# A state-space stage rebuilt: the carried state scaled ahead of its product, high spreads on ScalarE, convolutions first

## The chip, the cores and the metric

The kernel runs on one core of a Trainium2 chip. A core has TensorE (matrix products, 128 by 128, with weight loads of their own), VectorE, ScalarE (functions from loaded tables, copies), GpSimd and SyncE, which here issues DMAs. The metric is the device time of one execution in microseconds.

## The reference, cut to what matters

`x` is 2048 tokens by 512, f32. Four layers follow one another, each on the layer norm of `x` and added to it: attention, a feed-forward layer, a state-space layer (`_L0_attn_b_ref`) and the feed-forward layer again. The change lies in the third:

```python
zxbcdt = jnp.einsum('bld,di->bli', hidden_states, W_in)
# split into gate (1024), xBC (1056), dt (16); xBC = silu(conv over 4 tokens); x, Bm, Cm from xBC
dt = jax.nn.softplus(dt + dt_bias)
dA = jnp.exp(dt * A)
def step(h, inp):
    h = h * dA_t[:, :, None, None] + (dt_t[:, :, None] * x_t)[..., None] * B_t[:, None, None, :]
    y = jnp.einsum('bhpn,bn->bhp', h, C_t)
y = (y + D_skip * x) * silu(gate)
y = y * jax.lax.rsqrt(mean(y * y) + EPS) * norm_w
return jnp.einsum('bld,do->blo', y, W_out)
```

There are 16 heads of 64 columns, with 16 states each, B and C shared by the heads.

## The kernel before, in words

`build_program` runs `build_qkv`, `build_attention`, `build_ffn`, `build_ssm` and `build_ffn`. Only `build_ssm` is touched (some 1028 to 1620 us of the span). It takes the tokens in `BLOCKS` = 4 blocks of 512, each of `J` = 4 chunks of 128 tokens. Each engine has a program of its own, written out by hand with semaphores, and loops over the blocks; so the order of every engine is the order of the calls in its loop. Products in f32 are made from a high and a low part (`u_hi`, `u_lo`, `w_hi`, `w_lo`), three matmuls for one; a matmul of plain f32 stands in the trace as two records.

For each block:

- `convolved(b, n)`, n = 0 to 8: TensorE projects 128 columns of u (12 matmuls of 512 columns) into one of two banks `proj`; ScalarE copies that to `line` (`fill`), VectorE mixes four taps into `mixed` (`convolve`), ScalarE takes the SiLU (`silu`), TensorE turns it to token rows (`rows`, L1917), ScalarE stores them to `x_tok` or `bc_tok` (`store_tok`). Convolution 0 carries B, C and dt; `step_logs` and `logs` make `la`, the logarithm of the decay per token and head, from it, split into `la_hi` and `la_lo`.
- `gate_half(b, q, half)`: 12 matmuls, the gate of chunk q; `open_gate` on ScalarE takes its SiLU into `gate`.
- For each chunk q, in four parts p of four heads: the logarithms are multiplied with a triangle `upto` into `spread` (high part by GpSimd, in chunk 0 by VectorE; low part by GpSimd, L1493); `segment` multiplies both with `beyond_r` into a bank `seg`; ScalarE takes the exponential into `mix` (L1634); VectorE multiplies it with the masked product of C and B (L1801); `from_chunk` (L2019) multiplies it with `dtx`, which is x times dt (L1789), into `inside`: what the chunk gives to itself.
- `from_state` (L2005) multiplies C with the carried state into `across`; VectorE then scales each head by its decay and adds it to `y` (L1812, 16 small operations a chunk). `y` begins as x times D (`skip`, on GpSimd), takes `inside` (L1825) and the gate, and TensorE turns it (`turn_y`, L1934), ScalarE makes `y_hi` (L1544), VectorE `y_lo` (L1681). `project` (L1956) makes the output, two halves of 12 matmuls, and `add_out` adds it.
- `to_state` (L2029) multiplies B with `tail_x` (dtx times the decay to the chunk's end, GpSimd), VectorE decays the state (L1820) and adds to it (L1834). `decays` makes the sums behind these decays, three matmuls, and ScalarE their exponentials.

On TensorE the gate of chunk q and the projection of chunk q - 1 stand between the segments and the products of chunk q, so a block runs: nine convolutions, gate of chunk 0, then the chunks with a gate and a projection in each. The last `turn_y` and projection of a block stand in the next one, behind its first convolutions. `order`, a list of the uses of the two `proj` banks, says which use must have been read before a bank is written again.

## Time and profile before

| | us |
|---|---|
| median of 3 runs | 1892.42 |
| lowest and highest | 1888.05, 1894.23 |
| the profiled execution, its own time | 1890.12 |
| its span | 1888.4 |
| TensorE busy | 1700.3 (90%) |
| VectorE busy | 1333.1 (71%) |
| ScalarE busy | 1013.9 (54%) |
| GpSimd busy | 557.4 (30%) |
| TensorE's mean granted clock, share of full | 0.956 |

Times in the profile are microseconds from the span's start. PE is TensorE, PEld its weight loads, DVE VectorE, ACT ScalarE and POOL GpSimd; a line such as L1981 is that of the kernel printed above. A timeline row has the start, the duration, the engine and line, the operation with output and inputs, its shape and the number of merged instructions, and in brackets the idle time before it with what ended it. Busy times of merged matmuls overlap, so the difference of two starts says what a piece costs.

### The profile page before, as it was taken

How to read it: one execution, taken by the hardware profiler on the slowest of the kernel's cores; microseconds unless marked ns; L12 is line 12 of the kernel's file. 1: busy time of each engine (PE TensorE's matmuls, PEld its weight loads, DVE VectorE, ACT ScalarE, POOL GpSimd, SP SyncE). 2: the span in 40 equal slices, each digit the busy share in tenths (PEclk: the TensorE clock that was granted, in tenths of full speed). 3: DMA queues.
4: the chain of work that ended last, by engine and by line, in shares of the span. 5: the costliest groups of instructions: out<-in, count | busy, mean ns of one | idle time of the engine just before them, and what ended most of it. 6: DMA issues, size and time to landing. Idle time of an engine off the chain costs nothing. (4 is left out here: it accounts for less than half of the span.)

```text
span 1888.4 us, 24997 instructions
## 1 busy us (share of the span) xinstructions
PE 1700.3 (90%) x8648; PEld 1152.9 (61%) x8648; DVE 1333.1 (71%) x1595; ACT 1013.9 (54%) x1474; POOL 557.4 (30%) x372
## 2 busy tenths in 40 slices
PE   6978999999999998899997589889889888799998
PEld 5743333444444444688886467667767666688886
DVE  5869999999999997343344787787787778243343
ACT  4568998899889874432222643443443533442221
POOL 5652211110001110540111456146056065450110
PEclk9989999999999999899998789989989989899999
DMA  3872221223311300520111400100100100521110
GB/s 108 227 226 61 55 75 46 52 58 105 79 35 52 73 7 29 175 90 26 67 67 55 142 1 23 45 0 22 45 0 22 45 6 22 166 76 67 67 45 23
DMA packets 62200, 122.04 MB, mean 65 GB/s; under 512 B 10896, under 2 KB 11024, under 8 KB 61968
## 3 DMA queue, kind: packets, MB, share of 16 engines
q1 hardware_dynamic: 62096, 120.73, 21.3%
q8 instruction: 56, 0.92, 0.2%
q14 instruction: 48, 0.39, 0.1%
HBM read 93.19 MB, written 27.39 MB: 64 GB/s over the span
## 5 line engine op out<-in xcount | busy, mean ns | idle before, releaser
L691 DVE TENSOR_TENSOR at_sums<-at_sums,at_probs 128x2048 f32<-128x2048 f32 x224 | 540.7, 2414 | 23.4 <-ACT at_probs L657 1.7
L657 ACT ACTIVATE at_probs<-at_lg 128x1024 f32<-128x1024 f32 x431 | 419.5, 1037 | 52.9 <-PE at_lg L773 46.0
L773 PE MATMUL at_lg<-q_stack,k_stack 128*128 128x512 f32 x1024 | 306.9, 418 | 37.3 <-ACT at_probs L657 25.8
L773 PEld LDWEIGHTS at_lg<-q_stack,k_stack 128*128 128x128 f32 x1024 | 176.0, 190 | 212.1 <-ACT at_probs L657 145.6
L1136 PE MATMUL f_gu_ps<-f_u_hi,f_gu_hi 128*128 128x512 f32 x704 | 280.6, 399 | 7.1 <-ACT f_gu_hi L1014 4.1
L1136 PE MATMUL f_gu_ps<-f_u_lo,f_gu_hi 128*128 128x512 f32 x704 | 280.5, 398 | 0.0
L784 PE MATMUL at_pv<-at_probs,v_all 128*32 128x512 f32 x2048 | 246.0, 598 | 0.0
L1075 DVE SCALAR_TENSOR_TENSOR f_h<-f_gu_ps,f_scale,f_act_g 128x512 f32<-128x512 f32 x88 | 66.0, 750 | 204.4 <-ACT f_act_g L1023 204.2
L606 POOL TENSOR_TENSOR at_enc<-at_pv_sb,at_inverse 128x512 f32<-128x512 f32 x15 | 42.5, 2836 | 465.6 <-DMA at_inverse<-den_inverse 465.6
L1023 ACT ACTIVATE f_act_g<-f_gu_ps,f_scale 128x512 f32<-128x512 f32 x88 | 60.6, 689 | 209.1 <-PE f_gu_ps L1136 209.1
L1136 PEld LDWEIGHTS f_gu_ps<-f_u_hi,f_gu_hi 128*128 128x128 f32 x704 | 133.9, 190 | 40.5 <-issue 5.9
L1136 PEld LDWEIGHTS f_gu_ps<-f_u_lo,f_gu_hi 128*128 128x128 f32 x704 | 133.7, 190 | 32.5
L1153 PE MATMUL f_acc<-f_dn_hi,f_h_hi 128*128 128x512 f32 x352 | 139.5, 396 | 0.0
L1153 PE MATMUL f_acc<-f_dn_hi,f_h_lo 128*128 128x512 f32 x352 | 139.2, 395 | 0.0
L1493 POOL TENSOR_TENSOR ss_spread_lo<-ss_upto,ss_la_lo 128x512 fp32r<-128x512 f32 x64 | 89.2, 1393 | 144.6 <-PE ss_seg L1981 78.1
L784 PEld LDWEIGHTS at_pv<-at_probs,v_all 128*32 128x32 f32 x2048 | 53.5, 109 | 123.3 <-issue 89.4
L1079 DVE TENSOR_TENSOR f_h_lo<-f_h,f_h_hi 128x512 fp32r<-128x512 f32 x88 | 66.3, 754 | 87.0 <-ACT f_h_hi L1028 87.0
L1028 ACT ACTIVATE f_h_hi<-f_h 128x512 fp32r<-128x512 f32 x88 | 55.7, 633 | 121.5 <-PE f_acc L1153 75.1
L1634 ACT ACTIVATE ss_mix<-ss_seg 128x512 f32<-128x512 f32 x64 | 36.8, 598 | 143.4 <-PE ss_inside L2019 90.7
L1801 DVE TENSOR_TENSOR ss_mix<-ss_mix,ss_cb 128x512 f32<-128x512 f32 x64 | 98.8, 1588 | 5.5 <-ACT ss_mix L1634 5.5
L1713 DVE SCALAR_TENSOR_TENSOR ss_mixed<-ss_line,ss_conv,ss_mixed 128x512 f32<-128x512 f32 x108 | 87.5, 810 | 2.6
L1493 POOL TENSOR_TENSOR ss_spread_hi<-ss_upto,ss_la_hi 128x512 fp32r<-128x512 f32 x48 | 62.2, 1297 | 78.8 <-PE ss_seg L1981 78.8
(222 smaller groups left out, 3058.3 us busy)
## 6 DMA issues: line engine op xcount, KB each, us to landing
q_stack<-qk_turned SPq DMA_DIRECT2D x64, 256.0 KB, 5.9
stage<-w_ffn SPq DMA_DIRECT2D x11, 768.0 KB, 7.7
f_stage<-w_ffn SPq DMA_DIRECT2D x11, 512.0 KB, 3.6
qk_turned<-qkv_rot_hi SPq DMA_DIRECT2D x4, 1280.0 KB, 5.0
qk_turned<-qkv_rot_lo SPq DMA_DIRECT2D x4, 1280.0 KB, 8.8
stage<-w_ffn SPq DMA_DIRECT2D x9, 512.0 KB, 3.7
qkv_x<-x SPq DMA_DIRECT2D x16, 256.0 KB, 4.8
k_stack<-qk_turned SPq DMA_DIRECT2D x16, 256.0 KB, 5.6
```

The lines of the kernel that those rows point to most:

```text
L657: act.activation(wide, lg[:, low:high + 1, :].rearrange("p h t -> p (h t)"), ACT.Exp, scale=SCALE).then_inc(exp_done, 1)
L691: dve.tensor_tensor(acc[:, :], first, probs[:, k % RING, :], ALU.add).then_inc(added, 1)
L773: last = pe.matmul(lg[:, bank, :], k_stack[:, u % KV_HEADS, s * P:(s + 1) * P], q_stack[u % 2][:, 2 * half + h, :], start=True, stop=True)
L784: last = pe.matmul(pv[h * HEAD:(h + 1) * HEAD, :], v_all[:, s, g * HEAD:(g + 1) * HEAD], probs[:, k % RING, h * BLOCK:(h + 1) * BLOCK], st ...
L1023: act.activation(act_g[:, :], gu_ps[:, slot(i), 0, :], ACT.Silu, scale=scale[:, 0, i:i + 1]).then_inc(silu_done, 1)
L1075: dve.scalar_tensor_tensor(out=h[:, :], in0=gu_ps[:, slot(i), 1, :], scalar=scale[:, 1, i:i + 1], in1=act_g[:, :], op0=ALU.mult, op1=ALU.m ...
L1079: dve.tensor_tensor(h_lo[:, i % 2, :], h[:, :], h_hi[:, i % 2, :].bitcast(F32), ALU.subtract).then_inc(h_split, 1)
L1136: last = pe.matmul(gu_ps[:, slot(i), half, :], w[:, i, k, cols], v[:, k, :], start=(parts == "hi" and k == 0 and n == 0), stop=(parts == ( ...
L1153: last = pe.matmul(acc[:, j, :], a[:, i % 2, cols], w[:, i, :], start=(i == 0 and n == 0), stop=(i == I_TILES - 1 and n == len(terms) - 1))
L1493: last = pool.tensor_tensor(dst[:, :, :], upto[:, :].unsqueeze(1).to_broadcast([P, PART, P]), log[:, q, p * PART:(p + 1) * PART].bitcast(F ...
L1713: ins = dve.scalar_tensor_tensor(out=dst[:, :], in0=src[:, k:k + BLOCK], scalar=conv_sb[:, n, k:k + 1], in1=dst[:, :], op0=ALU.mult, op1=A ...
L1801: dve.tensor_tensor(part, part, cb[:, q, :].unsqueeze(1).to_broadcast([P, PART, P]), ALU.mult).then_inc(mix_made, 1)
```

## The change

The blocks, chunks and heads stay. What differs:

- **The state's share.** The 16 small operations that scaled `across` are gone. Instead `grow_sums` (TensorE, 16 matmuls of 32 by 128 per chunk, plain f32) makes the running sums of the decay for all heads, `growth` (ScalarE) their exponentials and `weigh_c` (VectorE) multiplies C with them. `from_state` then is 16 matmuls of 64 columns, one for each head, that add to what `from_chunk` left in `inside`. The state's own decay is the last column of the same exponentials.
- **To the state.** The decay to the chunk's end is multiplied with B (`weigh_b`, 128 by 512) and not with `dtx` (`tail_x`, 128 by 1024), so `to_state` is 16 matmuls of 64 columns.
- **High spreads.** All on ScalarE (`spread_high`), four copies of 128 columns with a scale for each head.
- **Order.** Gate rows (0,0) and (1,0), (0,1) and (1,1) stand between the convolutions, `rows` of n - 1 right behind convolution n from n = 2 on, the other four gate halves between the last rows and the segments of chunk 0. The chunks have no gate; the projection of q - 1 stands in chunk q behind `from_state`. Chunk 3's `turn_y` stands at the block's end, behind the projection of chunk 2.
- **Buffers.** `line`, `mixed` and `mix` share one tile `work`, and `y` is `x_tok` itself, scaled in place. The gate has four rows, one per chunk. The banks `across` become `to_add` and `grow`. The order of the weight pieces follows the new order of use.

**TensorE, in the chunk loop behind a chunk's third segment.** `ss_x_tok` is `y` after the change, `ss_dt` stands for `la`, `ss_to_add` and `ss_grow` are the new banks. Before:

```order
L1981 MATMUL ss_seg<-ss_spread_hi,ss_beyond_r 128x512
L1981 MATMUL ss_seg<-ss_spread_lo,ss_beyond_r 128x512
L1934 MATMUL ss_inside<-ident,ss_y 128x128 x8
L2005 MATMUL ss_across<-ss_state,ss_c_rows 128x256 x2
L2004 ISA
L2005 MATMUL ss_across<-ss_state,ss_c_rows 128x256
L2004 REGISTER_ALU
L2005 MATMUL ss_across<-ss_state,ss_c_rows 128x256
L1972 REGISTER_ALU
L1978 REGISTER_ALU
L1981 MATMUL ss_seg<-ss_spread_hi,ss_beyond_r 128x512
L1981 MATMUL ss_seg<-ss_spread_lo,ss_beyond_r 128x512
```

After:

```order
L2039 MATMUL ss_seg<-ss_spread_hi,ss_beyond_r 128x512
L2039 MATMUL ss_seg<-ss_spread_lo,ss_beyond_r 128x512
L1995 MATMUL ss_inside<-ident,ss_x_tok 128x128 x8
L2106 ISA
L2112 MATMUL ss_to_add<-ss_dtx,ss_tail_b 32x64 x16
L2052 MATMUL ss_grow<-ss_upto,ss_dt 32x128 x16
L2031 REGISTER_ALU
L2036 REGISTER_ALU
L2039 MATMUL ss_seg<-ss_spread_hi,ss_beyond_r 128x512
L2039 MATMUL ss_seg<-ss_spread_lo,ss_beyond_r 128x512
```

`from_state` stood between `turn_y` and the fourth segment, with the projection's two halves behind that; now `to_state` and `grow_sums`, 16 narrow matmuls each, stand there, and the next `from_chunk` follows the fourth segment directly.

**ScalarE, in the chunk loop behind the second exponential.** Before:

```order
L1634 ACTIVATE ss_mix<-ss_seg 128x512
L1549 ACTIVATE ss_gate,ss_ssq<-ss_y 128x1024
L1598 ISA
L1601 ACT_TABLE_LOAD
L1601 ACTIVATE ss_gate<-ss_proj 128x512
L1598 REGISTER_ALU
L1601 ACTIVATE ss_gate<-ss_proj 128x512
L1544 ACTIVATE ss_y_hi<-ss_inside 128x1024
L1630 REGISTER_ALU
```

After (`ss_work` is `mix`):

```order
L1637 ACTIVATE ss_work<-ss_seg 128x512
L1621 REGISTER_ALU
L1624 ACTIVATE ss_spread_hi<-ss_upto,ss_la_hi 128x128 x4
L1637 ACTIVATE ss_work<-ss_seg 128x512
L1561 ACTIVATE ss_gate,ss_ssq<-ss_x_tok 128x1024
L1621 REGISTER_ALU
L1624 ACTIVATE ss_spread_hi<-ss_upto,ss_la_hi 128x128 x4
L1637 ACTIVATE ss_work<-ss_seg 128x512
L1556 ACTIVATE ss_y_hi<-ss_inside 128x1024
L1642 REGISTER_ALU
L1647 ACTIVATE ss_growing<-ss_grow 128x512
L1631 REGISTER_ALU
```

The gate's two SiLUs with their table load are gone from the chunk, the square stands in the chunk still, and four copies for the high spread stand ahead of each exponential; `y_hi` comes behind the third exponential.

**GpSimd, at the start of a block's chunk 0.** Before:

```order
L1493 TENSOR_TENSOR ss_spread_lo<-ss_upto,ss_la_lo 128x512
L1490 REGISTER_ALU
L1493 TENSOR_TENSOR ss_spread_lo<-ss_upto,ss_la_lo 128x512
L1490 REGISTER_ALU
L1493 TENSOR_TENSOR ss_spread_lo<-ss_upto,ss_la_lo 128x512
L1490 REGISTER_ALU
L1493 TENSOR_TENSOR ss_spread_lo<-ss_upto,ss_la_lo 128x512
L1500 ISA
L1504 ISA
L1505 TENSOR_TENSOR ss_y<-ss_x_tok,ss_heads 128x1024
```

After:

```order
L1489 TENSOR_TENSOR ss_spread_lo<-ss_upto,ss_la_lo 128x512
L1488 REGISTER_ALU
L1489 TENSOR_TENSOR ss_spread_lo<-ss_upto,ss_la_lo 128x512
L1496 ISA
L1497 REGISTER_ALU
L1498 TENSOR_TENSOR ss_tail_b<-ss_bc_tok,ss_tail_decay 128x512
L1488 REGISTER_ALU
L1489 TENSOR_TENSOR ss_spread_lo<-ss_upto,ss_la_lo 128x512
L1488 REGISTER_ALU
L1489 TENSOR_TENSOR ss_spread_lo<-ss_upto,ss_la_lo 128x512
```

`weigh_b` (`ss_tail_b`) of chunk 0 moved ahead of the low spreads of its parts 2 and 3, and `skip`, here 128 by 1024, stayed behind them.

```diff
+    gates = [(0, 0), (1, 0), (0, 1), (1, 1), (2, 0), (2, 1), (3, 0), (3, 1)]
+    gates_before_last = gates.index((3, 0))
+    order = [("conv", 0), ("out", -1), ("conv", 1), ("conv", 2), ("gate", 0, 0), ("conv", 3), ("cb", 0),
+             ("conv", 4), ("conv", 5), ("gate", 1, 0), ("conv", 6), ("conv", 7), ("gate", 0, 1), ("conv", 8),
+             ("gate", 1, 1), ("gate", 2, 0), ("gate", 2, 1), ("gate", 3, 0), ("gate", 3, 1),
+             ("out", 0), ("out", 1), None, ("turn", 0), ("out", 2)]
...
     def _(pool):
...
+        def weigh_b(b, q):
+            pool.wait_ge(state_done, J * b + q + PRIME)
+            pool.wait_ge(decay_made, b + 1 + PRIME)
+            pool.tensor_tensor(
+                tail_b[:, :, :], bc_tok[:, q, B_ROW:B_ROW + 32].unsqueeze(1).to_broadcast([P, SSM_HEADS, 32]),
+                tail_decay[:, q * SSM_HEADS:(q + 1) * SSM_HEADS].unsqueeze(2).to_broadcast(
+                    [P, SSM_HEADS, 32]), ALU.mult).then_inc(tail_b_made, 1)
...
         with pool.Fori(0, BLOCKS) as b:
-            with pool.If(b > 0):
-                gate_rms(b - 1, J - 1)
             pool.wait_ge(la_made, b + 1)
+            spread_low(b, 0, 0)
+            spread_low(b, 0, 1)
+            weigh_b(b, 0)
+            spread_low(b, 0, 2)
+            spread_low(b, 0, 3)
+            skip(b, 0)
             for q in range(J):
...
+                if q < J - 1:
+                    spread_low(b, q + 1, 0)
+                    spread_low(b, q + 1, 1)
+                    if q == 2:
+                        pool.wait_ge(veps_made, b + 1)
+                        pool.tensor_tensor(rstd[:, :], veps[:, :], neg_half[:, 0:J],
+                                           ALU.pow).then_inc(rstd_made, 1)
+                    spread_low(b, q + 1, 2)
+                    weigh_b(b, q + 1)
+                    spread_low(b, q + 1, 3)
+                    skip(b, q + 1)
+                gate_rms(b, q)
...
     def _(act):
...
+        def spread_high(b, q, p):
+            act.wait_ge(la_made, b + 1)
+            act.wait_ge(seg_done, J * PARTS * b + PARTS * q + p + PRIME)
+            for k in range(PART):
+                h = p * PART + k
+                last = act.activation(spread[0][:, k, :], upto[:, :], ACT.Copy,
+                                      scale=la_hi[:, q, h:h + 1].bitcast(F32))
...
+        def growth(b, q):
+            act.wait_ge(grow_done, J * b + q + 1)
+            if q == 0:
+                act.wait_ge(w_split, len(pieces))
+            act.wait_ge(grown_c_made, J * b + q + PRIME)
+            act.wait_ge(state_decayed, J * b + q + PRIME)
+            act.activation(grown[:, :, :].rearrange("p h t -> p (h t)"), grow[:, :],
+                           ACT.Exp).then_inc(grow_exp, 1)
+        def tail_decays(b):
+            act.wait_ge(sums_done, b + 1)
+            act.wait_ge(tail_b_made, J * b + PRIME)
+            act.activation(tail_decay[:, :], inside[:, 0:J * SSM_HEADS], ACT.Exp).then_inc(decay_made, 1)
...
+            steps = [(fill, 0), (silu, 0), (fill, 1), (store_tok, 0), (step_logs, 0),
+                     (silu, 1), (fill, 2), (open_gate, (0, 0)), (store_tok, 1), (fill, 3), (silu, 2),
+                     (store_tok, 2), (fill, 4), (silu, 3), (store_tok, 3), (fill, 5), (silu, 4),
+                     (open_gate, (1, 0)), (store_tok, 4), (fill, 6), (silu, 5), (store_tok, 5),
+                     (fill, 7), (silu, 6), (open_gate, (0, 1)), (store_tok, 6), (fill, 8), (silu, 7),
+                     (open_gate, (1, 1)), (store_tok, 7)]
...
+            spread_high(b, 0, 0)
+            silu(b, 8)
+            open_gate(b, (2, 0))
+            spread_high(b, 0, 1)
+            store_tok(b, 8)
+            open_gate(b, (2, 1))
+            seg_to_mix(b, 0, 0)
+            spread_high(b, 0, 2)
+            tail_decays(b)
+            seg_to_mix(b, 0, 1)
+            growth(b, 0)
+            seg_to_mix(b, 0, 2)
+            spread_high(b, 0, 3)
+            seg_to_mix(b, 0, 3)
+            open_gate(b, (3, 0))
+            open_gate(b, (3, 1))
+            for q in range(J - 1):
+                spread_high(b, q + 1, 0)
+                spread_high(b, q + 1, 1)
+                seg_to_mix(b, q + 1, 0)
+                spread_high(b, q + 1, 2)
+                seg_to_mix(b, q + 1, 1)
+                square_y(b, q)
+                spread_high(b, q + 1, 3)
+                seg_to_mix(b, q + 1, 2)
+                high_y(b, q)
+                growth(b, q + 1)
+                seg_to_mix(b, q + 1, 3)
...
     def _(dve):
...
-            for h in range(SSM_HEADS):
-                cols = slice(h * SSM_HEAD, (h + 1) * SSM_HEAD)
-                i = q * SSM_HEADS + h
-                last = dve.scalar_tensor_tensor(out=y[:, cols], in0=across[:, cols],
-                                                scalar=decay[:, 0, i:i + 1], in1=y[:, cols],
-                                                op0=ALU.mult, op1=ALU.add)
...
+            dve.tensor_tensor(grown_c[:, :, :], grown[:, :, :],
+                              c_rows[:, q * P:(q + 1) * P].unsqueeze(1).to_broadcast([P, PART, P]),
+                              ALU.mult).then_inc(grown_c_made, 1)
...
+            weigh_mix(b, 0, 0)
+            scale_x(b, 0)
+            weigh_mix(b, 0, 1)
+            weigh_mix(b, 0, 2)
+            weigh_c(b, 0)
+            weigh_mix(b, 0, 3)
             for q in range(J):
-                chunk(b, q)
+                if q < J - 1:
+                    weigh_mix(b, q + 1, 0)
+                gated_y(b, q)
+                if q < J - 1:
+                    weigh_mix(b, q + 1, 1)
+                    weigh_mix(b, q + 1, 2)
+                    gate_eps(b, q)
+                    y_low(b, q)
+                    next_state(b, q)
+                    scale_x(b, q + 1)
+                    weigh_c(b, q + 1)
+                    weigh_mix(b, q + 1, 3)
+                else:
+                    next_state(b, q)
+                    with dve.If(b < BLOCKS - 1):
+                        low_u(b + 1)
+                    gate_eps(b, q)
+                    y_low(b, q)
+                if q:
...
     def _(pe):
...
+        def grow_sums(b, q):
+            pe.wait_ge(la_made, b + 1)
+            if q == 0:
+                pe.wait_ge(u_split, J * (b + 1) + PRIME)
+            pe.wait_ge(grow_exp, J * b + q + PRIME)
+            for k in range(PART):
+                for g in range(GROUPS):
+                    h = PART * g + k
+                    last = pe.matmul(grow[32 * g:32 * g + 32, k * P:(k + 1) * P],
+                                     la[:, q, h:h + 1].to_broadcast([P, 32]), upto[:, :],
+                                     start=True, stop=True, tile_position=(0, 32 * g))
+            last.then_inc(grow_done, 1)
...
+            for pair in range(2):
+                for k in range(PART):
+                    for n, g in enumerate((pair, pair + 2)):
+                        rows = slice(32 * g, 32 * g + 32)
+                        h = PART * g + k
+                        if pair and k == 0:
+                            pe.wait_ge(across_half, 2 * c + n + 1)
+                        last = pe.matmul(inside[:, h * SSM_HEAD:(h + 1) * SSM_HEAD], grown_c[rows, k, :],
+                                         state[rows, k * SSM_HEAD:(k + 1) * SSM_HEAD],
+                                         start=False, stop=(pair == 1 and k == PART - 1),
+                                         tile_position=(32 * g, 0))
...
+            for k in range(PART):
+                for g in range(GROUPS):
+                    h = PART * g + k
+                    last = pe.matmul(to_add[32 * g:32 * g + 32, k * SSM_HEAD:(k + 1) * SSM_HEAD],
+                                     tail_b[:, h, :], dtx[:, h * SSM_HEAD:(h + 1) * SSM_HEAD],
+                                     start=True, stop=True, tile_position=(0, 32 * g))
             last.then_inc(state_done, 1)
...
-            for n in range(3, CONV_TILES):
-                convolved(b, n)
-                if n == 4:
-                    products(b)
-                rows(b, n - 2)
             gate_half(b, 0, 0)
-            rows(b, CONV_TILES - 2)
+            rows(b, 1)
+            convolved(b, 3)
+            products(b)
+            rows(b, 2)
+            convolved(b, 4)
+            rows(b, 3)
+            convolved(b, 5)
+            gate_half(b, 1, 0)
+            rows(b, 4)
+            convolved(b, 6)
+            rows(b, 5)
+            convolved(b, 7)
+            gate_half(b, 0, 1)
+            rows(b, 6)
+            convolved(b, 8)
+            gate_half(b, 1, 1)
+            rows(b, 7)
             segment(b, 0, 0)
-            gate_half(b, 0, 1)
-            rows(b, CONV_TILES - 1)
+            decays(b)
+            gate_half(b, 2, 0)
+            rows(b, 8)
             segment(b, 0, 1)
-            from_state(b, 0)
-            decays(b)
+            gate_half(b, 2, 1)
+            grow_sums(b, 0)
+            gate_half(b, 3, 0)
             segment(b, 0, 2)
-            gate_half(b, 1, 0)
+            gate_half(b, 3, 1)
...
+            for q in range(J - 1):
+                from_chunk(b, q)
+                segment(b, q + 1, 0)
                 from_state(b, q)
-                segment(b, q, 3)
-                project(b, q - 1, ("out", q - 1), 0)
-                project(b, q - 1, ("out", q - 1), 1)
+                segment(b, q + 1, 1)
+                if q:
+                    project(b, q - 1, ("out", q - 1), 0)
+                segment(b, q + 1, 2)
+                if q:
+                    project(b, q - 1, ("out", q - 1), 1)
+                turn_y(b, q)
+                to_state(b, q)
+                grow_sums(b, q + 1)
+                segment(b, q + 1, 3)
             from_chunk(b, J - 1)
+            from_state(b, J - 1)
+            to_state(b, J - 1)
             with pe.If(b < BLOCKS - 1):
                 turn_u(b + 1)
-            to_state(b, J - 1)
-        turn_y(BLOCKS - 1, J - 1)
+            project(b, J - 2, ("out", J - 2), 0)
+            project(b, J - 2, ("out", J - 2), 1)
+            turn_y(b, J - 1)
         for half in range(2):
             project(BLOCKS, J - 1, ("out", -1), half)
```

## Rows read from the trace of the kernel before

**Rows 1.** Windows: us, then busy (count) of PE, PEld, DVE, ACT, POOL, clock, DMA

```profile
1201.50:1338.20 136.70, 122.78 (x623) 94.64 (x624) 105.58 (x201) 58.94 (x92) 58.53 (x41) 0.94 0.07 23
1265.30:1291.00 25.70, 25.04 (x129) 19.15 (x128) 18.18 (x37) 12.21 (x17) 17.88 (x13) 0.95 0.07 21
```

**Rows 2.** TensorE's timeline, landmarks: start, duration, line, operation, count, [idle before, releaser]

```profile
1039.81 0.77 PE L1903 MATMUL ss_proj<-ss_u_hi,ss_w_hi 128*128 128x512 f32 x1 [2.74 <-POOL ss_w_lo L1473]
...
1198.19 0.47 PE L1903 MATMUL ss_proj<-ss_u_hi,ss_w_hi 128*128 128x512 f32 x1 [1.49 <-DVE ss_u_lo L1721]
...
1227.38 0.63 PE L1917 MATMUL ss_seg<-ident,ss_mixed 128*128 128x128 f32 x4 [1.63 <-ACT ss_mixed L1560]
...
1253.58 1.00 PE L2019 MATMUL ss_inside<-ss_dtx,ss_mix 128*128 128x64 f32 x8
...
1279.97 3.68 PE L2019 MATMUL ss_inside<-ss_dtx,ss_mix 128*128 128x64 f32 x32
...
1325.86 3.68 PE L2019 MATMUL ss_inside<-ss_dtx,ss_mix 128*128 128x64 f32 x32
...
1334.84 0.47 PE L1903 MATMUL ss_proj<-ss_u_hi,ss_w_hi 128*128 128x512 f32 x1 [1.54 <-DVE ss_u_lo L1721]
```

**Rows 3.** The same timeline, the pieces of chunk 1

```profile
1283.45 0.48 PE L1981 MATMUL ss_seg<-ss_spread_hi,ss_beyond_r 128*128 128x512 f32 x1
...
1284.00 0.39 PE L1927 MATMUL ss_proj<-ss_w_hi,ss_u_hi 128*128 128x512 f32 x1
...
1286.88 0.64 PE L2029 MATMUL ss_across<-ss_tail_x,ss_bc_tok 128*32 128x256 f32 x8
...
1290.83 1.03 PE L1934 MATMUL ss_inside<-ident,ss_y 128*128 128x128 f32 x8
1291.79 1.53 PE L2005 MATMUL ss_across<-ss_state,ss_c_rows 32*128 32x256 f32 x8
```

**Rows 4.** Groups by line, whole span: busy us, mean ns, then idle before

```profile
L784 PE MATMUL at_pv<-at_probs,v_all 128*32 128x512 f32 x2048 | 246.0, 598 | 0.0
...
L1812 DVE SCALAR_TENSOR_TENSOR ss_y<-ss_across,ss_decay,ss_y 128x64 f32<-128x64 f32 x256 | 50.4, 270 | 0.0
...
L1634 ACT ACT_TABLE_LOAD x16 | 20.5, 1283 | 0.3
...
L241 ACT ACTIVATE v_all<-qkv_proj 128x128 f32<-128x128 f32 x16 | 4.4, 278 | 0.0
```

**Rows 5.** Timeline of TensorE's weight loads, `from_state` of chunk 0

```profile
1247.35 0.30 PEld L2005 LDWEIGHTS ss_across<-ss_state,ss_c_rows 32*128 32x128 f32 x4 [0.36 <-issue]
...
1248.10 0.38 PEld L2005 LDWEIGHTS ss_across<-ss_state,ss_c_rows 32*128 32x128 f32 x4 [0.45 <-PE ss_across L2005]
```

**Rows 6.** ScalarE's timeline, SiLU of convolution 3 in blocks 0 and 1

```profile
1082.83 0.63 ACT L1560 ACTIVATE ss_mixed<-ss_mixed 128x512 f32<-128x512 f32 x1 [2.83 <-DVE ss_mixed L1713]
...
1226.60 0.63 ACT L1560 ACTIVATE ss_mixed<-ss_mixed 128x512 f32<-128x512 f32 x1 [3.98 <-DVE ss_mixed L1713]
```

**Rows 7.** Timelines of VectorE and ScalarE, the path of y

```profile
1271.90 1.23 DVE L1681 TENSOR_TENSOR ss_y_lo<-ss_inside,ss_y_hi 128x1024 fp32r<-128x1024 f32 x1 [2.36 <-ACT ss_y_hi L1544]
...
1291.90 1.02 ACT L1544 ACTIVATE ss_y_hi<-ss_inside 128x1024 fp32r<-128x1024 f32 x1 [0.74 <-PE ss_inside L1934]
...
1308.94 1.22 DVE L1825 TENSOR_TENSOR ss_y<-ss_y,ss_inside 128x1024 f32<-128x1024 f32 x1 [2.15 <-PE ss_inside L2019]
```

**Rows 8.** Timelines of GpSimd and VectorE, two operations on the state

```profile
1305.46 1.04 POOL L1493 TENSOR_TENSOR ss_spread_hi<-ss_upto,ss_la_hi 128x512 fp32r<-128x512 f32 x1 [2.73 <-PE ss_seg L1981]
...
1305.62 1.16 DVE L1820 TENSOR_TENSOR ss_state<-ss_state,ss_state_decay 128x256 f32<-128x256 f32 x1
...
1312.91 0.42 DVE L1834 TENSOR_TENSOR ss_state<-ss_state,ss_across 128x256 f32<-128x256 f32 x1 [1.30 <-PE ss_across L2029]
```

**Rows 9.** Windows of two stretches of low clock, columns as in Rows 1

```profile
1257.20:1260.60 3.40, 3.27 (x17) 3.24 (x17) 3.40 (x13) 0.00 (x0) 2.42 (x2) 0.58 0.00 0
...
1296.50:1299.50 3.00, 2.98 (x7) 2.42 (x8) 3.00 (x2) 0.00 (x0) 3.00 (x3) 0.50 0.00 0
```

347 lines of the change are left out of this document (128 added, 219 removed).

## The prediction

> **What bounds the kernel now.** The change touches only the state-space stage, so I read the views that split it by time. The windows first [rows 1]: in one steady block (512 tokens) of 136.7 us TensorE is busy 122.8, VectorE 105.6, GpSimd 58.5 and ScalarE 58.9; between 1265.3 and 1291.0 it is 25.0 of 25.7. So TensorE is the engine next to its limit, VectorE is second, and the other two wait. Then TensorE's timeline. It gives the landmarks of block 1 [rows 2]: first convolution 1198.19, transposes of convolution 3 at 1227.38, `from_chunk` of chunk 0, 1 and 3 at 1253.58, 1279.97 and 1325.86, next block 1334.84. The block is 136.65 us, made of 55.4 (convolutions), 26.4 (chunk 0), 45.9 (chunks 1 and 2) and 9.0 (tail). Start to start, TensorE's pieces cost [rows 2, 3]: `from_chunk` 3.5 (1279.97 to 1283.45), a segment 0.55, 12 matmuls of 512 columns (a convolution, half a gate row, half a projection) 2.88, `to_state` 0.64, `turn_y` 0.96, `from_state` 1.53. With 9 convolutions, 8 gate halves and 8 projection halves at 2.8, 9 transposes at 0.36, 16 segments at 0.5, the four-per-block pieces above, and about 3.5 for the sums, products and transposes of u, TensorE has some 111 us of work at the 2.4 GHz level. The other 26 are waits and slow clock.
>
> **What the change removes.** On VectorE: 16 small multiply-adds per chunk, 50.4 us for 256 and so 3.15 a chunk [rows 4], and four high spreads per block. On GpSimd: 12 high spreads per block and half of the tail weighting. On ScalarE: 4 table loads of 1.28 per block [rows 4], by the order of both programs. None of these stands on TensorE. VectorE's gain is real, about 14 us of a block, but TensorE is busier than VectorE, so it pays only where TensorE waits for VectorE.
>
> **What it adds to TensorE.** (a) `grow_sums`, 16 matmuls per chunk of 32 by 128, each in two passes, so 32 records. (b) `to_state` becomes 16 matmuls of 64 columns in place of 4 of 256. (c) `from_state` becomes 16 matmuls (32 records) of 64 columns in place of 4 of 256. The trace has no such shapes, so bounds: `from_chunk` runs 32 records of 64 columns in 3.5, 0.109 each, bound by its full-width weight loads; that is the upper end for each. The lower end is concurrency of tiles. The weight loads of two row groups in `from_state` go at 4 in 0.30, with one wait of 0.45 for a half [rows 5]: 32 at about 0.05 plus the wait is 2.2. The column-tiled matmuls of attention take 0.12 each of busy time while one lasts 0.598 [rows 4], so four or more overlap; `to_state` in 0.64 lets eight overlap. Lower ends are 0.6 for (b) and 1.0 for (a). I take 2.4 for `from_state` (its own row group pattern is kept), 1.2 for `to_state` and 1.5 for `grow_sums`, near the tiled rows and above them for the number of instructions. Per block: 4 x (0.87 + 0.56 + 1.5) less 0.5 for the sums dropped, +11.2, to 122 us of work; by the ends +6 (4 x (0.67 + 0 + 1.0) - 0.5) and +35 (4 x (2.4 + 2.9 + 3.5) - 0.5).
> On the price of narrow matmuls the Trainium skill, "TensorEngine Tiling (Array Packing)", section "Instruction Overhead", gives about 60 cycles for each, however few its columns; as an estimate, at 2.4 GHz that is 25 ns, 0.8 for 32 records. By it `to_state` would be 0.8, `grow_sums` 1.0 and `from_state` 2.2, 4 us of work less per block, of which only `from_state`'s 0.2 per chunk lies on the path of the walk below: 1962 in place of 1965. The trace shows the tiled rows at that price only for wider matmuls.
>
> **What it moves.** I walk block 1 in the new order, by durations of rows. ScalarE's high spread is four instructions of 128 columns: its copies of 128 columns take 0.278 [rows 4], four of them 1.11, so 1.15 a spread.
> Convolutions: until convolution 3 is mixed the work is the same in amount (one gate half in place of convolution 5), so its SiLU starts at 28.4 after the block's start as now [rows 2, 6]. From there `rows` of n-1 stands right behind convolution n, and gates lie between: rows 3 at 29.2, convolution 5 to 32.4, gate to 35.2, convolution 6 to 38.4, 1.4 wait for a SiLU, convolution 7, gate, convolution 8 to 49.0, gate to 51.8, rows 7 to 52.2. Then ScalarE sets the pace: gate SiLU, copy, spread put segment (0,0) at 54.4 (2.2 idle), and again at 60.2 for (0,1) (1.7 idle). Segment (0,2) waits for GpSimd: its low spread stands behind `weigh_b`, which waits for the tail decays, which on ScalarE stand behind the SiLU of gate (2,1), a table load, an exp and a spread: 70.0 (2.2 idle). Last gate and segment: `from_chunk` of chunk 0 at 73.8. Before: 55.4, but with 5 gate halves fewer (14.0), so 4.4 worse.
> Chunk 0: `from_chunk` 3.5, segment to 4.5, `from_state` to 6.9, segment (1,2) behind spread, table load, exp, spread at 9.4; VectorE adds and multiplies y (1.22 each [rows 7], and two hand-overs) to 11.2, `turn_y`; ScalarE has the square, a spread and an exp ahead of `high_y`, which runs 14.2 to 15.3; `y_low` 1.23 to 16.5; then two small operations on the state (0.42 long [rows 8], so 0.33 from start to start by my estimate) and `scale_x`, of the size of the add, 1.22, next `from_chunk` at 19.0. Before 26.4, with a gate half and a projection more (8.6): 1.2 worse.
> Chunks 1 and 2: 3.5 + 0.55 + 2.4 + 0.6 + projection half 2.8 + 0.5 + 2.8 to `turn_y` at 13.1. Then a chain that nothing hides: `high_y` starts 1.07 after `turn_y` (1290.83 and 1291.90 [rows 3, 7]) and lasts 1.02, `y_low` 1.2, state 0.66, `scale_x` 1.22, together 5.3. TensorE has only 1.0 + 1.2 + 1.5 + 0.5 of other work there. And GpSimd is in the way: a state multiply took 1.16, since it was held until the GpSimd operation from 1305.46 was over, where the add of the same size took 0.42 [rows 8]; `weigh_b` and a low spread now stand just there, +1.0. Period 19.4, two of them 38.8; before 45.9 with 4 gate halves (11.3) more: 4.2 worse.
> Tail: `from_chunk` 3.5, `from_state` 2.4, `to_state` 1.2, u transposes 1.85, projection 5.6, `turn_y` 1.0: 15.5. Before 9.0 without that projection (5.7): 0.8 worse.
> Sum 73.8 + 19.0 + 38.8 + 15.5 = **147.1 against 136.65, +10.5 per block** at the full clock.
> **Clock.** The granted clock was 0.58 and 0.50 in two stretches [rows 9], each after some 3 to 6 us in which TensorE ran `from_chunk`, `turn_y` or `from_state` and waited; it rose again 3 to 5 us into 512-column work. All 147.1 is at the full level. The new chunk 0 has no gate or projection from `from_chunk` 0 to the first projection of chunk 1, 26 us. I let it run at 1.2 GHz from `from_state` 0 on: `from_chunk` 1 +3.5, `from_state` +2, four segments +2, the projection's first part +2, less what ScalarE hides: **+9 per block**. For the other chunks I take nothing; the upper end is 3 x 4 more.
> **Block 0** waits for weights: its SiLU 3 came 43.0 after its start (1082.83 - 1039.81) against 28.4 [rows 2, 6], and the whole block took 158.4 against 136.65. The new order needs gate weights sooner, but its later part is longer and hides more: 147.1 + 17 + 9 = 173, +15.
> Total: 3 x 19.5 + 15 = +73 on the profiled execution's 1890.1, and 2.3 for the median of the runs over it: **1965**.
>
> **Rivals.** *TensorE closes up (faster).* If the spreads and y's chain stay ahead of TensorE, a block costs its work, 122, plus about 7 of waits and slow clock: 129, -7.6, four times -30: 1862. It decides at the chain after `turn_y`: 5.3 to 6.3 us must fit under TensorE's 4.2 of other work and the spreads under 1 us each. For it speaks VectorE's load falling to some 90 us; against it that `from_chunk` needs `y_low` and `scale_x`, both after `turn_y`.
> *Full clock in the chunks (slower, less).* The same walk without the 9: 3 x 10.5 + 6 = +38: 1930.
> *Narrow matmuls one at a time.* `from_state` 3.95 and the two others 3.5: +1.55 on the path of four chunks, and +2.2 where `grow_sums` outlasts y's chain in three: +12.8 per block, +51: 2016. [rows 5] speak against it for `from_state`; the number of instructions for it in `grow_sums`.
> *Gains and losses cancel:* 1892, where `from_state` takes 2.2, the clock stays up and GpSimd is not in the way: 147.1 - 0.8 - 3 - 4 of ScalarE waits.
>
> **How the numbers follow.** Forecast 1965 (own range 1935 to 1995) 0.45; full clock 0.17; one at a time 0.15; faster 0.18; cancel 0.05. From 1875 to 2020 the range leaves out most of the faster case and the far end of the third. 0.3% is about what a measurement of this kernel tells from no change: faster 0.18, same 0.05, slower 0.77.
>
> **What would show it.** TensorE's idle time before `from_chunk` by VectorE's `scale_x` or `y_low` in chunks 1 to 3; idle before segments by ScalarE's spread; GpSimd before segment (0,2); granted clock near 0.5 after `from_chunk` 0; `from_state` near 2.4, `grow_sums` near 1.5. Wrong if the block is under 136 us, if TensorE's idle time per block is under 10 us, or if a spread is much under 1 us.

## The result, and the profile after

| | us | ratio to before, 95% interval |
|---|---|---|
| before, median of 4 runs | 1891.20 | |
| changed, median of 4 runs (2019.94 to 2026.45) | 2022.12 | 1.0695 (1.0669 to 1.0721) |
| changed, profiled execution, its span | 2021.53, 2019.8 | |

The change costs 131 us. The forecast was 1965 with a range to 2020: the sign was right, the size was not, and the time lies just outside the range. The first lines of the page show where not to look: TensorE is busy 100 us longer (1700.3 before), though the new narrow matmuls make only some 28 us of that at the durations that they have at the full clock (an estimate: 16 chunks of 2.34 - 1.53 + 1.06, less 0.5 a block for the dropped sums), and every other engine but ScalarE is busy less.

```profile
span 2019.8 us, 27543 instructions
PE 1799.9 (89%) x9912; PEld 1259.2 (62%) x9912; DVE 1260.8 (62%) x1339; ACT 1073.2 (53%) x1714; POOL 464.8 (23%) x324
```

The windows of block 2 (columns as in rows 1: length, busy times of PE, PEld, DVE, ACT and POOL, then the granted clock) say more. The first is its start up to `from_chunk` of chunk 0, the second chunk 0, the third chunk 1; the last three lie within chunks 0 and 1.

```profile
1400.25:1476.23 75.98, 64.61 (x314) 50.55 (x315) 40.45 (x76) 36.13 (x68) 8.29 (x6) 0.98 0.10 28
1476.23:1497.05 20.82, 16.30 (x145) 12.92 (x144) 10.00 (x13) 14.36 (x31) 5.23 (x6) 0.67 0.00 1
1497.05:1522.19 25.14, 22.50 (x169) 19.01 (x169) 11.68 (x13) 9.82 (x25) 8.38 (x8) 0.72 0.00 1
1480.00:1489.00 9.00, 6.32 (x37) 4.71 (x37) 3.36 (x3) 5.38 (x14) 2.08 (x2) 0.55 0.01 2
1500.00:1503.30 3.30, 3.30 (x17) 3.30 (x17) 0.00 (x0) 0.00 (x0) 1.23 (x2) 0.50 0.02 5
1514.00:1518.90 4.90, 4.89 (x83) 3.89 (x82) 1.08 (x3) 2.58 (x6) 0.77 (x1) 1.00 0.00 0
```

In chunk 1 TensorE is busy 22.5 of 25.1 us, and still the chunk is slow: the clock is 0.72 over the whole, 0.50 (1.2 GHz) in the second half of `from_chunk`, and 1.00 (2.4 GHz) from the second half projection to `grow_sums`. It rose within the first half projection. In block 1 before, it was 0.94 [rows 1]. The timeline of TensorE answers to rows 2, 3 and 9:

```profile
1471.09 0.77 PE L2039 MATMUL ss_seg<-ss_spread_hi,ss_beyond_r 128*128 128x512 f32 x1 [2.99 <-POOL ss_spread_lo L1489]
...
1476.23 3.68 PE L2098 MATMUL ss_inside<-ss_dtx,ss_work 128*128 128x64 f32 x32
1480.97 0.77 PE L2039 MATMUL ss_seg<-ss_spread_hi,ss_beyond_r 128*128 128x512 f32 x1 [1.06 <-ACT ss_spread_hi L1624]
...
1488.97 0.76 PE L2039 MATMUL ss_seg<-ss_spread_hi,ss_beyond_r 128*128 128x512 f32 x1 [1.66 <-ACT ss_spread_hi L1624]
...
1497.05 6.32 PE L2098 MATMUL ss_inside<-ss_dtx,ss_work 128*128 128x64 f32 x32 [1.06 <-DVE ss_dtx L1830]
...
1504.26 4.07 PE L2080 MATMUL ss_inside<-ss_state,ss_growing 32*128 32x64 f32 x32
...
1516.39 1.03 PE L1995 MATMUL ss_inside<-ident,ss_x_tok 128*128 128x128 f32 x8
1517.36 0.65 PE L2112 MATMUL ss_to_add<-ss_dtx,ss_tail_b 128*32 128x64 f32 x32
1517.83 1.06 PE L2052 MATMUL ss_grow<-ss_upto,ss_dt 128*32 128x128 f32 x32
1520.41 0.48 PE L2039 MATMUL ss_seg<-ss_spread_hi,ss_beyond_r 128*128 128x512 f32 x1 [1.52 <-POOL ss_spread_lo L1489]
...
1522.19 7.09 PE L2098 MATMUL ss_inside<-ss_dtx,ss_work 128*128 128x64 f32 x32 [1.07 <-DVE ss_dtx L1830]
...
1548.73 6.75 PE L2098 MATMUL ss_inside<-ss_dtx,ss_work 128*128 128x64 f32 x32 [1.08 <-DVE ss_dtx L1830]
...
1570.43 0.47 PE L1962 MATMUL ss_proj<-ss_u_hi,ss_w_hi 128*128 128x512 f32 x1 [0.43 <-issue]
```

Read the durations of L2098: 3.68 us behind the gates, as in every chunk but the first before [rows 2], then 6.32, 7.09 and 6.75. Read the idle times too: TensorE waits only 1.52 and 1.07 us between `grow_sums` and `from_chunk`. The idle time itself is small; what follows it is slow. The block takes 76.0 to the first `from_chunk`, then 20.8, 25.1, 26.5 and 21.7, together 170.2 against 136.65. The other steady block (1231.92 to 1400.25) takes 168.3, and block 0 takes 190.9.

The path from `turn_y` to `from_chunk`, on ScalarE (L1556), VectorE and GpSimd, answers to rows 7 and 8:

```profile
1517.52 1.03 ACT L1556 ACTIVATE ss_y_hi<-ss_inside 128x1024 fp32r<-128x1024 f32 x1 [1.96 <-PE ss_inside L1995]
...
1518.57 1.23 DVE L1732 TENSOR_TENSOR ss_y_lo<-ss_inside,ss_y_hi 128x1024 fp32r<-128x1024 f32 x1 [2.23 <-ACT ss_y_hi L1556]
1519.71 0.73 DVE L1868 TENSOR_TENSOR ss_state<-ss_state,ss_growing 128x256 f32<-128x256 f32 x1
1520.48 0.42 DVE L1873 TENSOR_TENSOR ss_state<-ss_state,ss_to_add 128x256 f32<-128x256 f32 x1
1520.82 1.22 DVE L1830 TENSOR_TENSOR ss_dtx<-ss_x_tok,ss_dt 128x1024 f32<-128x1024 f32 x1
...
1518.13 1.05 POOL L1498 TENSOR_TENSOR ss_tail_b<-ss_bc_tok,ss_tail_decay 128x512 f32<-128x512 f32 x1 [7.52 <-PE ss_to_add L2112]
1519.13 1.04 POOL L1489 TENSOR_TENSOR ss_spread_lo<-ss_upto,ss_la_lo 128x512 fp32r<-128x512 f32 x1
```

`turn_y` starts at 1516.39 and `from_chunk` at 1522.19: 5.8 us, of which `turn_y`, `to_state`, `grow_sums` and the fourth segment fill 3.2.

### The profile page after: what moved, and what is told of

Same layout as the page of the kernel before. It is cut to its first block and busy times, and to the rows that moved or that the text cites. A ratio compares the mean times of both kernels' runs of the same rounds, so it can differ in the third digit from the quotient of the medians.

```text
span 2019.8 us, 27543 instructions
## 1 busy us (share of the span) xinstructions
PE 1799.9 (89%) x9912; PEld 1259.2 (62%) x9912; DVE 1260.8 (62%) x1339; ACT 1073.2 (53%) x1714; POOL 464.8 (23%) x324
## 3 DMA queue, kind: packets, MB, share of 16 engines
q1 hardware_dynamic: 62096, 120.73, 19.7%
## 5 line engine op out<-in xcount | busy, mean ns | idle before, releaser
L691 DVE TENSOR_TENSOR at_sums<-at_sums,at_probs 128x2048 f32<-128x2048 f32 x224 | 541.0, 2415 | 23.1 <-ACT at_probs L657 1.6
L1839 DVE TENSOR_TENSOR ss_work<-ss_work,ss_cb 128x512 f32<-128x512 f32 x64 | 70.3, 1098 | 172.9 <-ACT ss_work L1637 172.9
L1624 ACT ACTIVATE ss_spread_hi<-ss_upto,ss_la_hi 128x128 fp32r<-128x128 f32 x256 | 81.4, 390 | 105.3 <-PE ss_seg L2039 105.3
L1489 POOL TENSOR_TENSOR ss_spread_lo<-ss_upto,ss_la_lo 128x512 fp32r<-128x512 f32 x64 | 68.4, 1068 | 285.8 <-PE ss_seg L2039 197.8
L2098 PE MATMUL ss_inside<-ss_dtx,ss_work 128*128 128x64 f32 x512 | 93.0, 367 | 12.8 <-DVE ss_dtx L1830 12.8
L2098 PEld LDWEIGHTS ss_inside<-ss_dtx,ss_work 128*128 128x128 f32 x512 | 91.0, 279 | 18.4 <-issue 18.0
```

Source lines behind the costliest of these rows:

```text
L691: dve.tensor_tensor(acc[:, :], first, probs[:, k % RING, :], ALU.add).then_inc(added, 1)
L1489: pool.tensor_tensor(spread[1][:, :, :], upto[:, :].unsqueeze(1).to_broadcast([P, PART, P]), la_lo[:, q, p * PART:(p + 1) * PART].bitcast( ...
L1624: last = act.activation(spread[0][:, k, :], upto[:, :], ACT.Copy, scale=la_hi[:, q, h:h + 1].bitcast(F32))
L1839: dve.tensor_tensor(part, part, cb[:, q, :].unsqueeze(1).to_broadcast([P, PART, P]), ALU.mult).then_inc(mix_made, 1)
L2098: last = pe.matmul(inside[:, cols], mix[:, h, :], dtx[:, cols], start=(h % (SSM_HEADS // 2) == 0), stop=False)
```

## The experiments

"Gate half" is 12 matmuls of 512 columns, and a filling matmul is one whose result nobody reads. Each ratio is to the kernel before, run in turn on the same chip; the chip isn't the same for all rows, and the kernel before took 1889 to 1892 us on them. So a difference of two medians of this table is good to some 3 us.

| kernel | median us | ratio (interval) |
|---|---|---|
| changed | 2022.12 | 1.0695 (1.0669 to 1.0721) |
| wide filling in both gaps | 1971.40 | 1.0414 (1.0396 to 1.0431) |
| narrow filling in both gaps | 1966.27 | 1.0399 (1.0380 to 1.0417) |
| narrow filling in the first gap | 1999.91 | 1.0576 (1.0548 to 1.0604) |
| `weigh_b` last | 1997.69 | 1.0564 (1.0544 to 1.0584) |
| high spreads not on ScalarE | 2007.68 | 1.0629 (1.0606 to 1.0652) |
| narrow filling and `weigh_b` last | 1947.41 | 1.0300 (1.0276 to 1.0323) |
| gates in the chunks, first try | 1987.79 | 1.0491 (1.0467 to 1.0515) |
| the same, mended | 1934.13 | 1.0227 (1.0197 to 1.0257) |
| and VectorE's spreads in chunk 0 | 1918.24 | 1.0145 (1.0127 to 1.0163) |
| and one gate half in each gap | 1886.46 | 0.9980 (0.9966 to 0.9994) |
| the last with narrow filling | 1886.75 | 0.9992 (0.9973 to 1.0011) |
| the kernel before with narrow filling | 1888.97 | 0.9994 (0.9983 to 1.0005) |

**Filling the gaps.** In the first kernel six wide matmuls stand behind `grow_sums` and four behind the fourth segment, in the three chunks of a block that have both (0 to 2, ahead of `from_chunk` of chunks 1 to 3); the second has narrow f32 ones in the same places.

```diff
                         grow_sums(b, q + 1)
+                        fill(b, ("out", q), 6)
                         segment(b, q + 1, 3)
+                        fill(b, ("out", q), 4)
...
+ wide:   pe.matmul(dst[:, :], beyond_r[:, :], w_hi[:, 0:512], start=True, stop=True)
+ narrow: pe.matmul(dst[:, 0:64], ident[:, :], upto[:, 0:64], start=True, stop=True)
```

> Ten matmuls of 512 columns, whose result nobody reads, stand in every chunk where TensorE idles (six behind grow_sums, 1.5 us of idle time there, four behind the fourth segment, 1.1 us). They only add work. Clock theory: TensorE falls to 1.2 GHz because turn_y, to_state, grow_sums and the two waits follow each other with little work in them, and from_chunk (7.1 instead of 3.5 us), from_state (4.07) and half of a projection then run slow. The wide matmuls keep the clock up over from_chunk at least: chunks 1 and 2 go from 26.4 us to 19 to 22, some 15 to 25 us per block in all, 1930 to 1965. Rival (TensorE waits for the chain from turn_y to scale_x and nothing else matters): no change, 2022 within 5, or up to 2030 where the filling is late.

> The same places, filled with ten f32 matmuls of 64 columns with a full weight load (two records each), about as long as the wide ones at full clock. Clock theory in the form that the width of the work counts: the clock falls as before, 2015 to 2030. Rival form, that only idle time lowers it: the same gain as with the wide ones, 1930 to 1965.

Work was added, and the kernel became 51 and 56 us faster, 6 and 1 us short of the expected range. The clock theory holds, and the rival, that only the chain counts, falls. The form of the theory by the width of the filling falls too: narrow matmuls do as much as wide ones, and the intervals overlap. That the idle time alone was at fault isn't shown by it, since the filling takes idle time away and adds work with full weight loads at once. Chunks 0 to 2 of block 2, narrow filling (L2122 is the filling):

```profile
1463.04 1.08 PE L2112 MATMUL ss_to_add<-ss_dtx,ss_tail_b 128*32 128x64 f32 x32
1463.90 1.94 PE L2052 MATMUL ss_grow<-ss_upto,ss_dt 128*32 128x128 f32 x32
1465.76 1.66 PE L2122 MATMUL ss_proj<-ss_upto,ident 128*128 128x64 f32 x12
...
1467.78 1.00 PE L2122 MATMUL ss_proj<-ss_upto,ident 128*128 128x64 f32 x8
1468.61 3.74 PE L2098 MATMUL ss_inside<-ss_dtx,ss_work 128*128 128x64 f32 x32
...
1473.35 2.34 PE L2080 MATMUL ss_inside<-ss_state,ss_growing 32*128 32x64 f32 x32
...
1482.25 1.04 PE L1995 MATMUL ss_inside<-ident,ss_x_tok 128*128 128x128 f32 x8
...
1488.05 3.92 PE L2098 MATMUL ss_inside<-ss_dtx,ss_work 128*128 128x64 f32 x32 [0.24 <-DVE ss_dtx L1830]
```

The clock comes back during this narrow work (`to_state` and `grow_sums` still run at half of it, 1.08 and 1.94 against 0.65 and 1.06), and `from_chunk` takes 3.74 in place of 6.32, `from_state` 2.34 in place of 4.07. `from_chunk` takes 3.7 to 3.9 us in all twelve chunks 1 to 3 with filling, and 4.9 to 7.1 without. From `turn_y` to the next `from_chunk` it is 5.80 us as before (1482.25 to 1488.05): the chain of y is as long as it was, and the gain lies in what runs behind it. The chunks of that block take 21.1, 19.4 and 19.7 and the block 153.9, 16 us less than 170.2. In block 1 the filling gives 11.7 us (168.3 to 156.7), since there the clock still fell in the projections (0.92 over chunks 1 and 2), and over the four blocks 14 each. The walk of the prediction at the full level, 147.1, is nearer, but not reached.

Is each gap needed? The third kernel leaves out the four ahead of `from_chunk`.

> The changed kernel with narrow filling in the first gap only (six, behind grow_sums); the 1.1 us ahead of from_chunk stay idle. With both gaps filled it was 1966, with none 2022. If the idle time behind narrow work is what lowers the clock, in proportion, 1980 to 2000; if any gap ahead of from_chunk is enough to lose it, above 2010; if the first gap alone matters, 1960 to 1975.

22 of the 56 us came back: the proportional case, at its very edge. `from_chunk` took 3.9 us in three of the twelve chunks 1 to 3 and 4.8 to 7.1 in the others, so with the gap of 1.1 us alone the clock mostly fell, not always.

**GpSimd's queue.**

```diff
-                            weigh_b(b, q + 1)
                             spread_low(b, q + 1, 3)
+                            weigh_b(b, q + 1)
...
-                    weigh_b(b, 0)
                     spread_low(b, 0, 2)
                     spread_low(b, 0, 3)
+                    weigh_b(b, 0)
```

> GpSimd makes the low spread of the fourth part ahead of weigh_b in every chunk, and weigh_b of chunk 0 comes behind all low spreads. Chain theory: in chunks 1 to 3 from_chunk waits for scale_x anyway, so only the wait of 3.0 us ahead of segment (0,2) goes: 4 times 1.5 to 3, 2010 to 2018. Rival (GpSimd's place in the queue is what costs): 1.5 us in three chunks and 3 in chunk 0 of each block, 1990 to 2000.

24 us less, the rival's range, but the places of the gain are not the rival's. The start of a block went from 76.0 to 71.7 us, more than the wait of 3.0 that ended there, since the gate half behind the wait had run slowly as well. In the chunks the wait of 1.52 ahead of the fourth segment vanished and came back for the most part ahead of `from_chunk` (rows from the changed order with `weigh_b` last, up to chunk 1 of block 2):

```profile
1471.44 0.50 PE L2039 MATMUL ss_seg<-ss_spread_hi,ss_beyond_r 128*128 128x512 f32 x1
...
1473.81 6.50 PE L2098 MATMUL ss_inside<-ss_dtx,ss_work 128*128 128x64 f32 x32 [1.64 <-DVE ss_dtx L1830]
```

Ahead of chunks 2 and 3 it is 2.3 us, and from `turn_y` to `from_chunk` 5.5 us instead of 5.8. The chain of y sets that time, as the theory had it, and the clock stays low behind it (6.50); block 2 gained 5.9 us, 4.2 of them at its start.

**The high spreads.** They go back to VectorE (chunk 0) and GpSimd (the others, `spread_both`, the high part and then the low one). The edit also puts the first `scale_x` of a block ahead of the first product with the mask on VectorE.

```diff
-                        spread_high(b, q + 1, 0)
...
-                            spread_low(b, q + 1, 0)
+                            spread_both(b, q + 1, 0)
```

> The high spreads go back to where they were, in one operation on VectorE for chunk 0 and on GpSimd for chunks 1 to 3, ahead of the low ones; everything else as changed. ScalarE's four copies took 1.27 us beside GpSimd's 1.04 for the low part; now GpSimd needs 2.1 for both. Theory (the spreads on ScalarE are no loss): chunks 1 to 3 each wait 1 us longer ahead of the second and fourth segment, the idle stretches grow and the clock stays low: 2025 to 2050. Rival (the four copies on ScalarE cause waits that one operation would not): 1990 to 2015.

My theory fell, for one of two places: 14 us less. The start of a block went from 76.0 to between 69.7 and 71.3 us and chunk 0 from 20.8 to 19.6, where TensorE no longer idles 1.94 and 1.46 us ahead of segments (0,0) and (0,1), nor 1.06 ahead of (1,0). In chunks 1 and 2 the sum went from 51.7 to 53.6, the way that the theory said for them. Where TensorE waits now, in block 2, is ahead of segments (0,2) and (1,2), for GpSimd:

```profile
1459.63 0.47 PE L2046 MATMUL ss_seg<-ss_spread_hi,ss_beyond_r 128*128 128x512 f32 x1 [1.85 <-POOL ss_spread_lo L1489]
...
1463.44 4.00 PE L2105 MATMUL ss_inside<-ss_dtx,ss_work 128*128 128x64 f32 x32
...
1474.53 0.76 PE L2046 MATMUL ss_seg<-ss_spread_hi,ss_beyond_r 128*128 128x512 f32 x1 [3.34 <-POOL ss_spread_lo L1489]
```

So high spreads on ScalarE are a gain of about 1 us each in chunks 1 and 2 and a loss of 5 to 6 us at the start of a block, where ScalarE has SiLUs, stores and a table load ahead of them. How much of the latter is the earlier `scale_x` isn't told apart.

**Both causes at once.**

> The changed order with the narrow filling matmuls (56 us less by themselves), weigh_b last (24 less by itself), and ten more filling matmuls in chunk 0, where TensorE waits 1.1 and 1.7 us for ScalarE's spread. If clock and GpSimd's queue are separate causes, both gains add and chunk 0 gives 1 to 2 us per block more: 1930 to 1945. If weigh_b's place cost its time through the clock, the sum is smaller: 1950 to 1960.

1947.41 lies between the two cases, nearer the first: 75 us less than the changed kernel, where the single gains would have made 80. The causes add nearly. Chunk 0 took 19.6 instead of 21.1 us and chunk 1 grew by as much or more (19.4 to 22.5 in block 2); with `weigh_b` last alone chunk 0 had been 19.2, so that a gain from the ten further filling matmuls isn't shown.

**The order undone, the arithmetic kept.** The gate halves go back into the chunks, and the convolutions to rows two behind (the diff in part):

```diff
-                    gate_half(b, 2, 1)
                     grow_sums(b, 0)
-                    gate_half(b, 3, 0)
                     segment(b, 0, 2)
-                    gate_half(b, 3, 1)
                     segment(b, 0, 3)
...
                         grow_sums(b, q + 1)
+                        gate_half(b, q + 1, 0)
                         segment(b, q + 1, 3)
+                        gate_half(b, q + 1, 1)
```

> The order of the kernel before is put back and the rebuilt arithmetic kept: convolutions with rows two behind, only the two gate halves of chunk 0 ahead of the chunks, and the gate halves of chunk q+1 in chunk q, one ahead of and one behind the fourth segment, where TensorE idled; ScalarE takes their SiLU during from_chunk, with two table loads. Clock theory and order as the cause: the start of a block goes from 76 to about 59 us, chunks to 20 to 22, the tail to 16 to 18, block about 138 instead of 171.7: 1885 to 1910. Rival (the narrow matmuls of the rebuilt stage are the cause, wherever the gates stand): from_chunk stays at 6 to 7 us in chunks 1 to 3 and the block above 155: 1960 to 2010.

The time lies in the rival's range, and not for its cause: `from_chunk` of chunks 1 to 3 ran at full clock (3.7 to 4.1 us; that of chunk 0 took 6.9), but block 1 took 163.7. The gap had only changed hands. A bank `proj` for the second half was still to be read by the output add, which stood last in VectorE's chunk:

```profile
1339.28 0.79 PE L1989 MATMUL ss_proj<-ss_w_hi,ss_u_hi 128*128 128x512 f32 x1 [3.32 <-DVE ss_res L1747]
```

This wait was my own, made by the order of the banks, and not the change's. It was mended together with `weigh_b`, which goes last as above:

```diff
                             gate_eps(b, q)
+                            if q:
+                                add_out(b, q - 1)
                             y_low(b, q)
```

> The gates in the chunks again, with two waits mended that the trace of the first try shows: TensorE waited 3.3 us for the output add before the second gate half of chunks 2 and 3 (now the add stands ahead of the low part of y), and 6.0 us for GpSimd's low spread behind weigh_b before segment (0,2) (now weigh_b is last). Order theory: chunks of 29.1 and 28.0 us go to 22 to 24, the start of a block from 64 to 57 to 59, and TensorE keeps its clock: 1900 to 1930 from 1988. Rival (the clock falls over the narrow matmuls all the same): above 1950.

1934.13 lies 4 us above the expected range: chunks 1 and 2 came as expected (21.6 and 23.2 us in block 1, no idle time in them), but chunk 0 kept its low clock, `from_chunk` 6.92 and `from_state` 4.07, behind 3.05 and 2.14 us of waiting for ScalarE's spreads.

```profile
1265.64 0.62 PE L2042 MATMUL ss_seg<-ss_spread_hi,ss_beyond_r 128*128 128x512 f32 x1 [3.05 <-ACT ss_spread_hi L1623]
...
1268.83 0.77 PE L2042 MATMUL ss_seg<-ss_spread_hi,ss_beyond_r 128*128 128x512 f32 x1 [2.14 <-ACT ss_spread_hi L1623]
```

> The kernel with the mended gates in the chunks (1934), and the high spreads of chunk 0 on VectorE. There TensorE waited 3.05 and 2.14 us for ScalarE's spreads ahead of segments (0,2) and (0,3), and ran from_chunk of chunk 0 at 6.9 us. If ScalarE's queue is the cause of that: 59 to 61 us go to 54 to 57 and from_chunk to 3.7 to 6: 1900 to 1918. If GpSimd's low spread ends as late: no change, 1928 to 1938.

1918.24, just above the expected range: the start of a block fell from 61.0 to 55.7, but `from_chunk` of chunk 0 stayed at 6.92, since VectorE's and GpSimd's spreads still left 2.1 and 1.9 us there. What is missing is work for the gap, and two gate halves were to be had (the diff in part, against the changed kernel; the pairs of gate halves around the fourth segment are gone):

```diff
-                    gate_half(b, 2, 1)
                     grow_sums(b, 0)
-                    gate_half(b, 3, 0)
+                    gate_half(b, 1, 0)
                     segment(b, 0, 2)
-                    gate_half(b, 3, 1)
+                    gate_half(b, 1, 1)
                     segment(b, 0, 3)
...
+                            gate_half(b, 2, 0)
                         segment(b, q + 1, 2)
...
                         grow_sums(b, q + 1)
+                        gate_half(b, *((2, 1), (3, 0), (3, 1))[q])
                         segment(b, q + 1, 3)
```

> Meant to beat both kernels. Gates stand where TensorE idles, one for each gap: (1,0) and (1,1) ahead of segments (0,2) and (0,3), (2,0) ahead of segment (1,2), and one half behind each grow_sums; high spreads of chunk 0 on VectorE, the others on ScalarE; weigh_b last; the output add ahead of y's low part. If the rebuilt arithmetic is no worse than the old one once TensorE has wide work in its gaps: start of a block 60 to 63, chunks 18 to 21, 20 to 22 and 18 to 20, tail 15.5, block 132 to 138: 1870 to 1905. If the narrow matmuls cost clock even so: 1915 to 1935, no better than the gates in pairs (1934).

1886.46, level with the kernel before: it is 0.2% less (0.9980, 0.9966 to 0.9994), and the same kernel with two matmuls more, below, can't be told from it. The block after block 0 takes 133.7 us against 136.7, the next one 136.6 as before. `from_chunk` and `from_state` of chunk 0, and the next `from_chunk`:

```profile
1250.12 4.00 PE L2111 MATMUL ss_inside<-ss_dtx,ss_work 128*128 128x64 f32 x32
...
1254.73 2.34 PE L2093 MATMUL ss_inside<-ss_state,ss_growing 32*128 32x64 f32 x32
...
1268.97 3.92 PE L2111 MATMUL ss_inside<-ss_dtx,ss_work 128*128 128x64 f32 x32 [0.63 <-DVE ss_dtx L1836]
```

So the rebuilt arithmetic, with the spreads of chunk 0 on VectorE, is worth what the old one is, and the loss of the change lies in its order and its queues.

**Does filling help anywhere?** Two last runs put narrow filling into the best kernel and into the kernel before.

> The kernel with one gate half in each gap (1886), with two narrow matmuls more in the 0.49 us behind from_chunk of chunks 1 and 2, where TensorE waits for GpSimd's low spread and then runs from_state in 3.2 and half a projection in 4.6 us. If even this gap decides over the clock, from_state takes 2.3 and the projection 3.0: up to 2.5 us a block, 1876 to 1882. If the gap is too short to matter: 1884 to 1889.

> The kernel before, with twelve narrow matmuls per block, nobody reads them, in three gaps of its chunk 0: 0.43 and 1.20 us between the parts of from_chunk, 1.33 us ahead of segment (1,1). In the trace from_chunk of chunk 0 takes 7.2 us there, of which 1.6 are waits, and the clock is low until 1267.8. If idle gaps in narrow work lower the clock in the old kernel too, from_chunk takes 5.3 and the gate half behind it 2.97 in place of 4.21: 3 to 4 us a block, 1874 to 1880. If VectorE, which makes the parts, is the bound there: no change, 1887 to 1893.

Neither gained. In the kernel before the clock now stayed up over the parts of `from_chunk` (1.10 us each, where the last two had shared 3.41), but TensorE then waited for VectorE's 16 small multiply-adds, `to_state` ran at half clock as before (1.08 us), and chunk 0 took 26.7 us against 26.4:

```profile
1255.37 1.10 PE L2021 MATMUL ss_inside<-ss_dtx,ss_mix 128*128 128x64 f32 x8
1256.81 1.10 PE L2021 MATMUL ss_inside<-ss_dtx,ss_mix 128*128 128x64 f32 x8 [0.34 <-DVE ss_mix L1801]
...
1259.88 1.08 PE L2031 MATMUL ss_across<-ss_tail_x,ss_bc_tok 128*32 128x256 f32 x8 [1.29 <-DVE ss_y L1812]
```

The slow clock in `from_chunk` cost nothing there, since another engine set the end. In the best kernel the filling moved `from_state` of chunk 2 from 3.2 to 2.3 us in block 0, while block 2 had a `from_chunk` of 4.9; its times scatter from 1878.99 to 1899.51.

## Why the prediction was wrong, step by step

- **What bounds it.** Right: TensorE is the engine next to its limit, and VectorE's gain did not pay. It was larger than I had it: the busy time of VectorE fell from 1333.1 to 1260.8 us over the span, and one multiplication of a part (L1839) takes 1.10 us on average where L1801 took 1.59. Half of the 64 of L1839 run beside no operation of GpSimd, at 0.69 us each.
- **The narrow matmuls.** Too dear, all three. At full clock `to_state` takes 0.65 (I took 1.2), `grow_sums` 1.06 (1.5), `from_state` 2.34 (2.4). They overlap, near the lower ends. The prediction weighed some 60 cycles for each matmul from the Trainium skill, "TensorEngine Tiling (Array Packing)", section "Instruction Overhead", and took from it 0.8, 1.0 and 2.2; `grow_sums` and `from_state` came near the last two, while 32 records of `to_state` start in 0.47 us (1517.36 to 1517.83). That is 15 ns a record, below the estimate of 25, and 29 ns for each of the 16 matmuls, above it; the trace doesn't say which of the two the page counts.
- **Rival "one at a time".** Its 2016 lies closest to the result, and it is refuted all the same: its cause did not take place, and the nearness is luck.
- **The walk.** Forecast, and in brackets block 2: start 73.8 (76.0), chunk 0 19.0 (20.8, mostly at low clock), chunks 1 and 2 38.8 (51.7), tail 15.5 (21.7). With narrow filling these are 76.1, 21.1, 39.2 and 17.5: where the clock stayed up, chunks 1 and 2 were right to 0.4 us. The chain after `turn_y` that nothing hides was seen: 5.8 us against 5.3 to 6.3. So was GpSimd ahead of segment (0,2), 3.0 us against 2.2. A spread took 1.27 us and not 1.15, since one of its copies takes 0.39 where the copy that I priced it by took 0.278.
- **The step that failed: the clock.** "For the other chunks I take nothing; the upper end is 3 x 4 more." I gave 9 us per block, all for the stretch without wide matmuls from chunk 0 to the first projection, and nothing for the chunks behind it. Block 2 missed by 14.1 (170.2 against 156.1), block 1 by 12.2: in block 2 12.9 in chunks 1 and 2, 6.2 in the tail, 2.2 at the start and 1.8 in chunk 0, less those 9. Measured, filling gives 16 us in block 2 (170.2 less 153.9) while chunk 0 still runs at low clock, and `from_chunk` and `from_state` of chunks 1 to 3 alone run 2.6 to 3.2 and 1.7 us longer each (6.32, 7.09 and 6.75 against 3.74, 3.92 and 3.92; 4.07 against 2.34 to 2.39). I had the signs in [rows 9]: both stretches of low clock came behind 3 to 6 us of such work with waits. The chain after `turn_y` is just that, `turn_y`, `to_state`, `grow_sums` and 2.6 idle us in 5.8, in each chunk, and I charged its idle time (5.3 us against 4.2 of work) and not what came behind. The upper end that I named, 9 + 12, falls short of the 23.1 that block 2 took over the walk, but by it the forecast would have been 48 us more, 2013.
- **ScalarE's spreads in chunk 0 and the place of `weigh_b`.** Priced by their waits alone, 4.4 us for the start, which came 6.6 us above the old one (76.0 against 55.4 and 14.0 for the gates). Taken away one at a time, `weigh_b`'s place gave 4.2 and the spreads some 5; no run of the changed order has both, so whether the two add isn't shown.
- **Block 0.** 190.9 against 173: the 14 of block 2 and 4 more. Of the 17 us that I added for the weights 14.6 are in the rows (43.0 against 28.4).
- **Two sums.** The terms of the chain (1.07, 1.02, 1.2, 0.66, 1.22) add to 5.2 and not 5.3. Those of the last rival, 147.1 - 0.8 - 3 - 4, give a block of 139.3 and so some 1903 us, not 1892.
- **What would show it.** The wait before `from_chunk` for `scale_x` is there (1.07), the clock too. ScalarE's spread is the wait ahead of the segments of chunk 1 that run in chunk 0 (1.06 and 1.66); in chunks 1 and 2 the one wait ahead of a segment is GpSimd's low spread behind `weigh_b` (1.52).

## What to carry to other kernels

A reorder that gathers wide matmuls in one place takes them away from the narrow work elsewhere: look for every stretch that is left with narrow matmuls and waits, and price the work behind it at the half clock as well (here `from_chunk` 6.3 to 7.1 us and not 3.7). Before such a change is judged, fill the gaps with matmuls that nobody reads; if that makes the kernel faster, that part of the loss (here 56 of 131 us) is the order's, and real work should go where the filling stood, one piece to a gap. Filling is no gain where another engine sets the end, as in the kernel before.

## What was not expected

- How little idle time costs how much: ahead of chunk 2 of block 2 TensorE idles 2.6 us, 1.52 and 1.07 apart by a segment, and the chunk is 6.8 us longer than with filling (26.5 against 19.7), although the filling made the chain of y no shorter (5.8 us in both).
- For the clock it made no difference whether the filling was wide (1971) or narrow with full weight loads (1966).
- What GpSimd beside it costs VectorE: the product with the mask took 0.69 us alone and 2.39 beside `skip`. Timelines of the changed kernel:

```profile
1515.59 0.69 DVE L1839 TENSOR_TENSOR ss_work<-ss_work,ss_cb 128x512 f32<-128x512 f32 x1 [3.30 <-ACT ss_work L1637]
...
1522.56 2.39 DVE L1839 TENSOR_TENSOR ss_work<-ss_work,ss_cb 128x512 f32<-128x512 f32 x1
...
1522.12 2.28 POOL L1506 TENSOR_TENSOR ss_x_tok<-ss_x_tok,ss_heads 128x1024 f32<-128x1024 f32 x1 [1.95 <-DVE ss_dtx L1830]
```

  VectorE's operation ended at 1524.95, 0.55 us after GpSimd's at 1524.40. The Trainium skill has this in "SBUF — State Buffer", section "SBUF: two separate sides": an operation of VectorE with two inputs in SBUF and one of GpSimd that reads SBUF share a pair of ports under an exclusive lock, and whoever comes second waits for the whole instruction. The trace agrees but for 0.14 us: behind GpSimd's end VectorE took 0.55 us, and alone 0.69.
